# Attention block on 8 cores: batch 0 loaded and measured in quarters, and all of its v computed ahead of its first scores

## The chip, the cores and the metric

The kernel runs on the 8 cores of one Trainium2 chip. Each core takes 4 of the 32 batches and works alone; nothing is exchanged. The time of a run is that of its slowest core, in microseconds (us) of the device.

## The reference, cut to what matters

```python
# x: (32, 256, 32, 32) float32; n = 32*32 = 1024 positions, c = 256 channels
def _gn(v, G=16, eps=1e-5):              # groups along the LAST axis: 16 groups of 2
    g = v.reshape(B_, H_, W_, G, C_ // G)
    m = jnp.mean(g, axis=(1, 2, 4), keepdims=True)
    s = jnp.var(g, axis=(1, 2, 4), keepdims=True)
    return ((g - m) / jnp.sqrt(s + eps)).reshape(v.shape)

z = _gn(x).reshape(b, c, n)
q = Wq @ z + bq;  k = Wk @ z + bk;  v = Wv @ z + bv
rel = (rel_h + rel_w).reshape(c, n)
attention = softmax(q^T k + rel^T q, axis=-1)        # 1024 x 1024 per batch
out = x + (v @ attention^T).reshape(b, c, w, h)
```

## The kernel before, in words

Every product is made of three float32r products of high and low parts (hi*hi, hi*lo, lo*hi), so each quantity has a `_hi` tile, rounded by ACT, and a `_lo` tile, the difference, by DVE or POOL.

**Algebra.** The scores are z^T u with u = A^T z + r. A = Wq^T Wk is made once (`prepare_a`, 4 products in full float32). r is a bias per channel and position that comes from rel_h, rel_w and bq (`rel_in` counts their loads). Batch 0's first half of u takes it by products of a table with a 0/1 matrix of "picks" (`first_u_chunks`), all other chunks take it as an addition on DVE (`u_add`) from `r_bias`, which POOL fills (`prepare_r`) from terms that PE turns out of the table (`turn_table`).

**Stages of a batch.** Normalisation: `bn_stats` on DVE, two small products on PE that average over partitions (mean, variance), centring and scaling of z on DVE and POOL, z_hi on ACT, z_lo on DVE or POOL. Then u in 4 chunks (two halves n of the positions times two halves m of the channels) and v in 4 chunks (v(0) to v(3)), each through one of two PSUM banks `stage`, used in turn (`staging_order`, `stage_bank`, `stage_read`). Then 8 score tiles of 128 rows by 1024 columns (`score_tile`, tile 0 to tile 7): DVE takes the row maximum, ACT the exponential (`exponent`) and, after a reciprocal on DVE, the scaling (`normalise`), DVE transposes 32x32 blocks, SP moves them by DMA, and the value products (`value_product`) sum v times the transposed weights.

**What sets the order.** Every engine's program is written out by hand, and each engine runs its own strictly in order. `SLOTS` says which u and v chunks and which statistics PE does after which score tile. During batch 0 the statistics and the normalisation of batch 1 are done as well: on POOL `u_low` of the last u chunk, `centre`, `scale_z`, `z_low`; ACT's `z_high(1, 0)` stands between the exponentials of tiles 3 and 4, `z_high(1, 1)` between those of 4 and 5. Score tiles alternate between two PSUM buffers, so tile s+2 waits for the exponential of tile s.

**The start.** SP issues all loads: batch 0's x in two halves of the channels, then wq, wk, rel_h, rel_w, bq, wv, batch 1's x. PE begins with 12 products on zeros (`keep_busy`), which have no use but to occupy it.

## Time and profile before

| | |
|---|---|
| time, median of 3 runs | 255.12 us (254.97 to 256.47) |
| the profiled execution | span 255.3 us on its slowest core, core 3; no other time is given for it |
| spans of the 8 cores | 248.5 to 255.3 us |
| busy, share of the span | PE 95%, DVE 71%, ACT 53%, POOL 31% |

The span runs from the first to the last instruction of a core. PE is TensorE's matmuls, PEld its weight loads, DVE is VectorE, ACT ScalarE, POOL GpSimd, SPq SyncE's queue. A row of the timeline gives start and length in us, engine, line of the kernel, operation, what it writes and reads, the shape and how many instructions are merged; in square brackets how long the engine idled before it and what ended that. Matmuls overlap, so the cost of one is read from the distance of two starts. PEclk is the granted TensorE clock as a share of 2.4 GHz, 0.50 being 1.2 GHz.

### The profile page before, as it was taken

Reading aid. Unit: us, or ns where it says so; the run is one execution under the profiler, and the core shown is the slowest. Engines: PE = TensorE matmul, PEld = TensorE weight load, DVE = VectorE, ACT = ScalarE, POOL = GpSimd, SP = SyncE. Lnnn points to the kernel's source line nnn. Section 1 sums busy time; section 2 is a strip of 40 time slices with the busy share of each in tenths; the row PEclk is TensorE's granted clock in tenths of the full one; section 3 lists DMA queues with packets and bytes.
Section 4 is the critical chain, followed back from the end, with each engine's and each line's share of the span. In section 5 each row is a group of like instructions: output and inputs, shape, how many; then the busy total and the mean of one; then the engine's idle time right before and its main releaser. Section 6 shows DMA issues by size and latency. Waiting matters only on the chain.

```text
span 255.3 us, 3134 instructions; the slowest of 8 cores (248.5 to 255.3 us)
## 1 busy us (share of the span) xinstructions
PE 243.2 (95%) x1162; PEld 201.2 (79%) x1162; DVE 180.8 (71%) x274; ACT 135.8 (53%) x177; POOL 79.1 (31%) x72
## 2 busy tenths in 40 slices
PE   7579999999999999999999999999999999999965
PEld 5435788788888888878878887878888888888964
DVE  1644789699888819777799729686859655978241
ACT  3033565788565446475656454576637556565020
POOL 5193249863225882011125981022022000000000
PEclk9896899999999999999999999999999999999979
DMA  6710404967920720818380810909370837082931
GB/s 156 250 57 1 166 1 63 271 161 145 255 94 4 156 91 0 210 39 185 78 224 10 192 54 9 233 10 212 70 213 9 212 71 204 9 224 50 244 93 41
DMA packets 18480, 30.43 MB, mean 119 GB/s; under 512 B 4640, under 2 KB 5408, under 8 KB 18464
## 3 DMA queue, kind: packets, MB, share of 16 engines
q1 hardware_dynamic: 18464, 30.22, 46.2%
q8 instruction: 9, 0.15, 0.2%
q14 instruction: 7, 0.06, 0.1%
HBM read 9.24 MB, written 4.19 MB: 53 GB/s over the span
## 4 chain that ended last, share of the span: by engine, by line
PE 47%; POOL 14%; DVE 14%; ACT 8%; DMA 6%; issue 5%; SPq 4%; POOLq 0%; DVEq 0%
PE scores L490 19%; PE sums L518 5%; PE sums L520 5%; PE sums L519 5%; POOL rstd L1077 4%; POOL front L1082 4%; DVE pt_lo L839 3%; DMA pt_raw<-blocks 3%; ACT probs L663 3%; DVE neg_max L853 3%; DMA bq_sb<-in_L_conv_bq 3%; DVE blocks L848 3%; ACT probs L670 2%; SPq L284 2%; PE stage L449 2%
## 5 line engine op out<-in xcount | busy, mean ns | idle before, releaser
L663 ACT ACTIVATE probs<-scores,neg_max 128x1024 f32<-128x1024 f32 x32 | 35.6, 1113 | 38.1 <-DVE neg_max L853 38.1
L848 DVE STREAM_TRANSPOSE blocks<-probs 128x1024 f32<-128x1024 f32 x32 | 39.7, 1241 | 14.5 <-ACT probs L670 14.3
L839 DVE TENSOR_TENSOR pt_lo<-pt_raw,pt_hi 128x1024 fp32r<-128x1024 f32 x28 | 37.8, 1349 | 15.2 <-ACT pt_hi L655 15.2
L853 DVE TENSOR_REDUCE neg_max<-scores 128x1 f32<-128x1024 f32 x32 | 38.9, 1215 | 11.0 <-PE scores L490 10.7
L1092 POOL TENSOR_TENSOR u_lo<-u_sum,u_hi 128x512 fp32r<-128x512 f32 x14 | 19.1, 1362 | 85.4 <-ACT u_hi L633 85.2
L518 PE MATMUL sums<-pt_hi,v_hi 128*128 128x512 f32 x112 | 44.3, 396 | 0.6 <-DVE pt_lo L839 0.5
L519 PE MATMUL sums<-pt_lo,v_hi 128*128 128x512 f32 x112 | 43.7, 390 | 0.0
L520 PE MATMUL sums<-pt_hi,v_lo 128*128 128x512 f32 x112 | 43.7, 390 | 0.0
L670 ACT ACTIVATE probs<-probs,row_inv 128x1024 f32<-128x1024 f32 x31 | 35.8, 1153 | 11.6 <-DVE row_inv L858 11.5
L490 PE MATMUL scores<-z_hi,u_hi 128*128 128x512 f32 x128 | 40.0, 394 | 0.0
L490 PE MATMUL scores<-z_lo,u_hi 128*128 128x512 f32 x128 | 39.9, 393 | 0.0
L490 PE MATMUL scores<-z_hi,u_lo 128*128 128x512 f32 x128 | 39.9, 393 | 0.0
L655 ACT ACTIVATE pt_hi<-pt_raw 128x1024 fp32r<-128x1024 f32 x28 | 29.2, 1050 | 12.2 <-issue 9.3
L490 PEld LDWEIGHTS scores<-z_hi,u_lo 128*128 128x128 f32 x128 | 24.3, 190 | 5.2
L490 PEld LDWEIGHTS scores<-z_lo,u_hi 128*128 128x128 f32 x128 | 24.3, 190 | 5.2
L490 PEld LDWEIGHTS scores<-z_hi,u_hi 128*128 128x128 f32 x128 | 24.3, 192 | 5.0
L518 PEld LDWEIGHTS sums<-pt_hi,v_hi 128*128 128x128 f32 x112 | 21.1, 188 | 5.7 <-DVE pt_lo L839 0.9
L520 PEld LDWEIGHTS sums<-pt_hi,v_lo 128*128 128x128 f32 x112 | 21.0, 188 | 4.6
L519 PEld LDWEIGHTS sums<-pt_lo,v_hi 128*128 128x128 f32 x112 | 21.1, 188 | 3.9
L464 PE MATMUL stage<-wvt_hi,z_hi 128*128 128x256 f32 x64 | 18.4, 287 | 0.2 <-DVE v_lo L830 0.2
L465 PE MATMUL stage<-wvt_lo,z_hi 128*128 128x256 f32 x64 | 18.1, 283 | 0.0
L466 PE MATMUL stage<-wvt_hi,z_lo 128*128 128x256 f32 x64 | 18.1, 283 | 0.0
(114 smaller groups left out, 353.9 us busy)
## 6 DMA issues: line engine op xcount, KB each, us to landing
pt_raw<-blocks SPq DMA_DIRECT2D x64, 256.0 KB, 4.6
resid<-in_x SPq DMA_DIRECT2D x8, 512.0 KB, 5.3
out<-resid SPq DMA_DIRECT2D x7, 512.0 KB, 5.6
front<-in_x SPq DMA_DIRECT2D x4, 512.0 KB, 7.7
front<-in_x SPq DMA_DIRECT2D x2, 1024.0 KB, 6.3
out<-resid SPq DMA_DIRECT2D x4, 128.0 KB, 2.0
wq_sb<-in_L_conv_Wq SPq DMA_DIRECT2D x1, 256.0 KB, 6.6
wk_sb<-in_L_conv_Wk SPq DMA_DIRECT2D x1, 256.0 KB, 7.1
```

What stands on the lines that cost most here:

```text
L464: pe.matmul(dst, z_hi[:, z, k, pos], wvt_hi[:, k, :], start=(k == 0), stop=False)
L490: mm = pe.matmul(dst[n], w[:, k, i], m[:, z, k, half_of(n)], start=(k == 0 and w is u_hi and m is z_hi), stop=(k == KC - 1 and w is u_lo))
L518: pe.matmul(sums[:, c, :], v_hi[:, t, w], pt_hi[:, slot, j, :], start=(t == 0), stop=False)
L519: pe.matmul(sums[:, c, :], v_hi[:, t, w], pt_lo[:, slot, j, :], start=False, stop=False)
L520: mm = pe.matmul(sums[:, c, :], v_lo[:, t, w], pt_hi[:, slot, j, :], start=False, stop=(t == T - 1))
L655: act.activation(pt_hi[:, slot].rearrange("p t (m c) -> p t m c", c=2 * Q32), of_tiles(pt_raw[:, h], 2 * quarter), ACT.Copy).then_inc(pt_h ...
L663: act.activation(probs[:, s % 2, :].rearrange("p (q t r) -> p q t r", q=QUADS, r=Q32), scores[s % 2][:].rearrange("p (t r q) -> p q t r", ...
L670: act.activation(probs[:, s % 2, :], probs[:, s % 2, :], ACT.Copy, scale=row_inv[:, s % 2:s % 2 + 1]).then_inc(normed, 1)
L839: dve.tensor_tensor(lo, of_tiles(pt_raw[:, h], 2 * quarter), hi.bitcast(F32), ALU.subtract).then_inc(pt_lo_done, 1)
L848: dve.transpose(blocks[:, slot, :, :, at], probs[:, s % 2, :].rearrange("p (q t r) -> p q t r", q=QUADS, r=Q32)).then_inc(turned, 1)
L853: dve.tensor_reduce(neg_max[:, s % 2:s % 2 + 1], scores[s % 2][:], AX.X, ALU.max, negate=True).then_inc(max_done, 1)
L1092: pool.tensor_tensor(u_lo[:, m, half_of(n)], u_sum[:, c % 2, :], u_hi[:, m, half_of(n)].bitcast(F32), ALU.subtract).then_inc(u_ready, 1)
```

## The change

- **Loads.** x of batch 0 comes in four quarters (`x0_in`), each with its own semaphore; wv follows ahead of wq and wk. rel_h, rel_w and the two halves of bq are issued by ACT (`load_vectors`) once the third quarter has landed.
- **Statistics of batch 0** are taken quarter by quarter (32 `bn_stats` of half the size in place of 16) and averaged over four parts; the spread between the quarters is computed on DVE (`first_spread`), no longer on POOL.
- **Zeros.** PE does three zeros products after each quarter's landing, ahead of the mean product, and two more ahead of the variance product: 14 more than before.
- **Centring and scaling of batch 0**: DVE centres and scales half (0,0) and scales half (1,0); POOL centres the other three halves and scales two, where it scaled three before.
- **u's bias by a direct product.** The table, the picks, their rounding and `turn_table` go; eight small float32 products (`prepare_terms`) give the terms at once, and all chunks of u take `u_add` and POOL's `u_low`.
- **v ahead.** `first_v_chunk` computes v(0) and v(1) ahead of u(0) and u(1), and v(2) and v(3) behind them, all ahead of tile 0. Slots 2 to 5 of batch 0 hold no v chunk any more.

```diff
-    "first": {0: [("u", 2)], 1: [("mean", 0), ("u", 3)], 2: [("var", 0), ("v", 0)], 3: [("v", 1)], 4: [("v", 2)],
-              5: [("v", 3)], 6: [("u", 0)], 7: [("u", 1)]},
+    "first": {0: [("u", 2)], 1: [("mean", 0), ("u", 3)], 2: [("var", 0)], 3: [], 4: [], 5: [], 6: [("u", 0)],
+              7: [("u", 1)]},
...
             for k in range(KC):
-                sp.dma_start(front[:, 0, k], x_dram[0, :, k]).then_inc(x_first[0][k], 16)
+                for n in range(2):
+                    sp.dma_start(front[:, 0, k, half_of(n)], x_dram[0, :, k, half_of(n)]).then_inc(x0_in[k][n], 16)
+            sp.dma_start(wv_sb[:], w_v.rearrange("(k p) c -> p k c", p=P)).then_inc(wv_in, 16)
...
+            def prepare_terms():
 
                 pe.wait_ge(rel_in, 64)
                 pe.wait_ge(bq_spread, 2)
...
+                    for k in range(KC):
+                        pe.matmul(dst, wq_sb[:, k, w], rel_sb[:, k, :], start=(k == 0), stop=False)
+                        mm = pe.matmul(dst, wk_sb[:, k, w], bq_rows[:, k, :], start=False, stop=(k == KC - 1))
...
             keep_busy(12)
...
+            for k in range(KC):
+                for n in range(2):
+                    pe.wait_ge(x0_in[k][n], 16)
+                    keep_busy(3)
+            first_mean()
             first_var_within()
...
+            turn_wv()
+            keep_busy(2)
+            first_var_between()
+            for m in range(KC):
+                for k in range(KC):
+                    prepare_a(m, k)
+            prepare_terms()
+            for c in range(2):
+                first_v_chunk(c)
+            for c in range(2):
+                u_chunk(0, c)
+            for c in range(2, 4):
+                first_v_chunk(c)
             for b in range(B):
                 for s in range(STEPS):
                     score_tile(b, s)
-                    if b == 0 and s == 0:
-                        turn_table()
...
+            def load_vectors():
+
+                act.wait_ge(x0_in[1][0], 16)
+                act.dma_start(rel_sb[:, :, 0:H], rel_h.rearrange("a (k p) b h -> p k (a b h)", p=P)).then_inc(rel_in, 16)
+                act.dma_start(rel_sb[:, :, H:], rel_w.rearrange("a (k p) w b -> p k (a w b)", p=P)).then_inc(rel_in, 16)
+                for k in range(KC):
+                    act.dma_start(bq_sb[:, k:k + 1], b_q.rearrange("(k p a) -> k p a", p=P, a=1)[k]).then_inc(rel_in, 16)
...
+            load_vectors()
+            wv_high()
             take_root()
-            a_high()
             z_high_half(0, 0)
             z_high_half(1, 0)
-            table_high_part()
+            a_high()
+            v_high(0, 0)
             z_high_half(0, 1)
+            v_high(0, 1)
             z_high_half(1, 1)
...
+            add_four(mean, "mean")
+            first_spread()
+            centre_half(0, 0)
+            dve.wait_ge(stat_mm, 2)
+            add_four(var, "var")
+            wv_low()
             invert_root()
             scale_half(0, 0)
+            scale_half(1, 0)
+            z_low_half(0, 0)
+            z_low_half(1, 0)
+            read_terms()
             a_low()
...
-            spread_of(0)
+            centre_half(1, 0)
+            centre_half(0, 1)
             spread_bq()
             centre_half(1, 1)
```

**Order, PE at the start.** PE's program between the first zeros and the transposes of wv, as it was (`local` holds the statistics, `wk_sb,wq_sb` is the product for A, `wq_sb,rel_sb` and `wk_sb,bq_rows` that for the table):

```order
L379 MATMUL scores<-wk_sb,wq_sb 128x256 [waits wqk_in,const_ready]
L359 MATMUL stage<-local,share_mean 128x32 [waits stats_done]
L366 MATMUL stage<-local,share 128x32 [waits stats_done]
L379 MATMUL scores<-wk_sb,wq_sb 128x256 [waits wqk_in]
L373 MATMUL stage<-spread,share_mean 128x32 [waits spread_done]
L379 MATMUL scores<-wk_sb,wq_sb 128x256 [waits wqk_in] x2
L390 MATMUL scores<-wq_sb,rel_sb 64x256 [waits bq_spread,rel_in]
```

and now, from the last quarter's zeros on:

```order
L342 MATMUL scores<-zeros 128x512 [waits x0_in11]
L342 MATMUL scores<-zeros 128x512 x2
L358 MATMUL stage<-local,share_four 128x64 [waits stats_done,const_ready]
L363 MATMUL stage<-local,share 128x64
L402 MATMUL sums<-ident,wv_sb 128x128 [waits wv_in]
L402 MATMUL sums<-ident,wv_sb 128x128 x3
L342 MATMUL scores<-zeros 128x512 x2
L367 MATMUL stage<-spread,share_four 128x64 [waits spread_done]
L380 MATMUL scores<-wk_sb,wq_sb 128x256 [waits wqk_in] x4
L393 MATMUL sums<-rel_sb,wq_sb 128x64 [waits bq_spread,rel_in]
```

The mean product no longer stands behind a product that needs wk; the transposes of wv moved ahead of A, and the wait for rel and bq stands behind A and ahead of every chunk of v and u.

**Order, PE in batch 0.** PE's program from tile 2's end to tile 3 (`wvt_hi,z_hi` and its like are v's products), as it was:

```order
L373 MATMUL stage<-spread,share_mean 128x32 [waits stage_read,spread_done]
L464 MATMUL stage<-wvt_hi,z_hi 128x256 [waits stage_read,wv_split]
L465 MATMUL stage<-wvt_lo,z_hi 128x256
L466 MATMUL stage<-wvt_hi,z_lo 128x256
L464 MATMUL stage<-wvt_hi,z_hi 128x256
```

and now:

```order
L374 MATMUL stage<-spread,share_mean 128x32 [waits stage_read,spread_done]
L467 MATMUL scores<-z_hi,u_hi 128x512 [waits exp_done]
L467 MATMUL scores<-z_hi,u_hi 128x512
L467 MATMUL scores<-z_lo,u_hi 128x512 x2
L467 MATMUL scores<-z_hi,u_lo 128x512 x2
```

Tiles 3, 4, 5 and 6 follow one another with nothing between them.

**Order, POOL at the start.** POOL's program behind its constants (`bq_rows` is bq spread over columns, which the terms need), as it was:

```order
L1046 TENSOR_TENSOR away<-local,mean 128x32 [waits stage_read]
L1050 TENSOR_TENSOR spread<-away 128x32 [waits away_done]
L1029 TENSOR_TENSOR bq_rows<-bq_rows,bq_sb 128x2x32 [waits rel_in,bq_spread]
L1059 TENSOR_TENSOR front<-front,mean 128x512 x2
L1066 TENSOR_TENSOR front<-front,rstd 128x512 [waits half_centred10,rstd_done]
```

and now:

```order
L1038 TENSOR_TENSOR front<-front,mean 128x512 [waits stage_read] x2
L1011 TENSOR_TENSOR bq_rows<-bq_rows,bq_sb 128x2x32 [waits rel_in,bq_spread]
L1038 TENSOR_TENSOR front<-front,mean 128x512 [waits stage_read]
L1045 TENSOR_TENSOR front<-front,rstd 128x512 [waits half_centred01,rstd_done]
L1045 TENSOR_TENSOR front<-front,rstd 128x512 [waits half_centred11,rstd_done]
```

Two centrings stand ahead of the wait for bq now, one behind it.

## Rows read from the trace of the kernel before

**Rows 1.** Cores of the profiled execution: span, mean granted clock.

```profile
core 3: 255.3 us, clock 0.973
core 4: 252.6 us, clock 0.979
```

**Rows 2.** Core 3 by stretches: length, busy PE, PEld, DVE, ACT, POOL, clock, DMA.

```profile
12.00:13.00 1.00, 1.00 (x4) 0.82 (x4) 0.84 (x4) 0.31 (x1) 0.00 (x0) 0.50 0.74 291
22.00:23.00 1.00, 1.00 (x3) 0.50 (x2) 0.26 (x1) 0.71 (x2) 0.00 (x0) 0.50 0.00 0
```

**Rows 3.** Core 3, timeline of the start, in order of time.

```profile
1.31 5.49 PE L349 MATMUL scores<-zeros 128*128 128x512 f32 x12 [1.31 <-POOL zeros L1003]
2.91 0.54 SPq L321 DMA_DIRECT2D rel_sb<-in_L_conv_rel_h  x1
4.67 1.00 SPq L324 DMA_DIRECT2D bq_sb<-in_L_conv_bq  x2
7.82 1.64 DVE L740 BATCH_NORM_STATS2 local<-front 128x6 f32<-128x128 f32 x8 [0.71 <-DMA front<-in_x]
9.37 0.67 PE L379 MATMUL scores<-wk_sb,wq_sb 128*128 128x256 f32 x2 [2.57 <-DMA wk_sb<-in_L_conv_Wk]
9.87 0.31 PE L359 MATMUL stage<-local,share_mean 128*128 128x32 f32 x2
10.22 0.19 DVE L748 TENSOR_REDUCE mean<-stage 128x16 f32<-128x32 f32 x1 [0.75 <-PE stage L359]
13.36 0.33 POOL L1029 TENSOR_TENSOR bq_rows<-bq_rows,bq_sb 128x64 f32<-128x64 f32 x1 [1.99 <-DMA bq_sb<-in_L_conv_bq]
13.57 0.69 DVE L781 TENSOR_TENSOR front<-front,rstd 128x512 f32<-128x512 f32 x1
14.40 0.62 ACT L614 ACTIVATE z_hi<-front 128x512 fp32r<-128x512 f32 x1
18.67 0.73 PE L422 MATMUL stage<-z_hi,at_hi 128*128 128x512 f32 x2 [1.87 <-ACT z_hi L614]
```

**Rows 4.** Timeline: first product behind tile 0 on core 4, then on core 3.

```profile
24.88 0.29 PE L399 MATMUL sums<-ident_r,table_hi 64*128 64x64 f32 x1
28.71 0.29 PE L399 MATMUL sums<-ident_r,table_hi 64*128 64x64 f32 x1
```

**Rows 5.** Timeline: tile 0 of batch 1 begins, core 4, then core 3.

```profile
62.43 0.61 PE L490 MATMUL scores<-z_hi,u_hi 128*128 128x512 f32 x2
66.26 0.62 PE L490 MATMUL scores<-z_hi,u_hi 128*128 128x512 f32 x2
```

**Rows 6.** Core 3, the chain of waits in batch 0: start, us, what.

```profile
30.93 2.75 PE scores L490 x12
38.15 1.29 POOL u_lo L1092
42.80 2.92 POOL rstd L1077
48.94 1.20 ACT probs L663 x2
```

**Rows 7.** Core 0, timeline: DVE's small operations beside POOL's centring.

```profile
12.00 1.04 DVE L768 SCALAR_TENSOR_TENSOR correction<-var,guess 128x16 f32<-128x16 f32 x1
11.86 2.26 POOL L1059 TENSOR_TENSOR front<-front,mean 128x512 f32<-128x512 f32 x2
```

**Rows 8.** Core 3, timeline: where a u chunk and a v chunk begin and end.

```profile
29.27 0.50 PE L449 MATMUL stage<-z_hi,at_hi 128*128 128x512 f32 x1
30.77 0.62 PE L490 MATMUL scores<-z_hi,u_hi 128*128 128x512 f32 x2
37.99 0.36 PE L464 MATMUL stage<-wvt_hi,z_hi 128*128 128x256 f32 x1
39.51 0.63 PE L490 MATMUL scores<-z_hi,u_hi 128*128 128x512 f32 x2
```

**Rows 9.** Core 3, timeline: the second half of batch 1's z.

```profile
53.01 2.40 POOL L1086 TENSOR_TENSOR z_lo<-front,z_hi 128x1024 fp32r<-128x1024 f32 x1 [2.96 <-ACT z_hi L621]
```

251 lines of the change are left out of this document (96 added, 155 removed).

## The prediction

> **What bounds the kernel now.** I read the cores first: the slowest, core 3, has the lowest mean clock, and core 4 is 2.7 us ahead of it [rows 1]. Two rows by stretches show why core 3 is last: its clock stood at 1.2 GHz at 12 us and again at 22 us [rows 2]. Then the timeline of the start. PE ends its zeros at 6.80; the mean product comes at 9.87 though the statistics were over at 7.82 + 1.64 = 9.46; DVE has the mean at 10.22; POOL stands until bq has landed, 13.36; PE waits until 18.67 for the second half channel of z_hi, which POOL scaled last [rows 3]. From there to the end PE is nearly gapless (95% of the span). The first product behind tile 0 begins at 24.88 on core 4 and 28.71 on core 3 [rows 4], tile 0 of batch 1 at 62.43 and 66.26 [rows 5]: batch 0 takes 37.55 us on both. So the cores differ ahead of tile 0, and behind batch 0, where core 4 has 252.6 - 62.43 = 190.2 us left and core 3 255.3 - 66.26 = 189.0. Last, the chain of waits inside batch 0: though PE is busy, the chain that ends last runs through POOL's normalisation of batch 1 (u_lo 38.15, the power 42.80) into the exponential at 48.94 [rows 6]. PE has hardly any slack to this chain. That is the row on which the forecast turns.
>
> **The start, part by part.** All on core 3.
>
> *Loads and statistics.* The halves of x landed at 7.82 - 0.71 - 1.64 = 5.47 and 7.82 [rows 3], so the quarters land about 4.3, 5.5, 6.6 and 7.8. Eight bn_stats take 1.64 on 128 elements; on 64 I estimate 1.1 (between 0.82, pure halving, and 1.64). Statistics end at 8.9 (8.6 to 9.5), 0.5 earlier.
>
> *Zeros.* 12 took 5.49, or 0.43 from start to start, the rate at 1.2 GHz; a product of this shape takes 2.75 / 12 = 0.23 at 2.4 [rows 3, 6]. The twelve new ones stand ahead of the mean product: 6.7 + 12 x 0.23 = 9.4, so PE, not DVE, sets the mean; at 0.43 it would be 11.9. I take 9.4, because the granted clock had risen by then: the first product of A, at 9.37, cost 9.87 - 9.37 = 0.50 [rows 3], and zeros that go on without a gap give it no cause to fall. Mean on DVE 0.35 later as before, at 9.75 against 10.22: 0.5 gained. This holds on every core whose x lands earlier too, so those that were ahead lose their lead.
>
> *Variance and root.* Spread (two small operations), variance within, four transposes and two zeros (0.46) put the variance product at about 10.7 and the variance at 11.1. DVE now puts wv_low (a 128x512 subtraction, 0.6) ahead of the root's inverse. And POOL centres from 9.95 on, beneath the inverse. On core 0 a small operation of DVE took 1.04 while POOL centred two halves in 2.26 [rows 7]: it ended when POOL's did. rstd so comes between 13.2 (POOL then waits for bq) and 14.3 (it does not). This row is at one with the Trainium skill (SBUF — State Buffer, section "SBUF: two separate sides"), where the pair of ports of DVE and GpSimd is an exclusive lock for a whole instruction. By that rule the inverse could lose one POOL operation for each of its three steps, 3 x 1.13, and rstd would be 16.2, the whole sum 2 us longer.
>
> *z.* Both first halves are scaled on DVE, 0.69 each, and rounded, 0.62 [rows 3]: z_hi(1,0) ends 2.0 behind rstd, 15.3 to 16.3, against 18.6 before. 2.3 or more gained, the best part of the change.
>
> *A and the terms.* wk lands about 10.2 (it was there at 9.37, and wv, as large, now goes ahead of it). A is four products of 0.50 [rows 3]: 10.9 to 12.9. The terms need rel and bq. SP took from 2.91 to 5.67 to issue these four loads, and bq landed 7.7 later, 13.36, behind wq and wk [rows 3]. Now ACT issues them from 6.6 to 9.4. Landing: below, 9.4 + 2.5 = 11.9, if nothing is in their way; above, 9.4 + 7.7 = 17.1. I take 13.5, since wv, wq and wk are then through, as wq and wk were before. Eight products of 64 columns in full float32: two passes each, 0.14 a pass, 2.2 (1.1 to 4.4 at the low clock). The terms end at 13.5 + 0.3 + 2.2 = 16.0. So v(0) starts at 16.3, whichever is last.
>
> *v, u, tile 0.* From here PE has all it needs and is the bound: four v chunks at 39.51 - 37.99 = 1.52, two u chunks at 30.77 - 29.27 = 1.50 [rows 8], a tile 2.75 [rows 6]. The chains v_high, v_low, u_add, u_high, u_low (0.6, 0.7, 0.7, 0.6, 1.3) fit beneath v(2) and v(3): u_low of the second chunk ends about 25.5, when tile 0's first half is on PE. Sum 16.3 + 6.1 + 3.0 + 2.75 = 28.1. Against 28.71 on core 3: 0.6 gained; against 24.88 on core 4: **3.2 lost**. Four v chunks (6.1) were added and some 5.5 of waits, table, picks and low clock removed.
>
> **Batch 0, the other side.** It loses 4 x 1.52 for v and 0.56 for the turned table, 6.6 us of PE. Counted from tile 0's end, on core 3 before: exponential 4 at 48.94 - 28.71 = 20.2, and POOL's z_lo, which PE's u(0) of batch 1 needs, 24.3 to 26.7 [rows 6, 9]. Nothing of that chain is removed but read_terms and the turn; it starts about 0.5 earlier. So exponential 4 ends at 21.1, tile 6, which needs it, waits on PE from 18.6 on, and u(0)'s second part waits for z_lo at 26.1. Then PE is full again: 0.7 of u, tile 7 2.75, u(1) 1.4, 24 value products at 0.23 = 5.4. Batch 0 ends at 36.3 in place of 37.55: **1.2 gained out of 6.6**. The rest becomes idle PE: 1.6, 2.5 and 1.5 us in three pieces.
>
> *The clock.* Such a gap has a price: PE idled 6.80 to 9.37 and the clock stood at 1.2 GHz at 12 us; it idled 1.87 ahead of 18.67 and did at 22 [rows 2, 3]. One fall in batch 0 of about 3 us at half rate would cost 1.6, less 1.0 that tile 6 has to spare: 0.6 (0 to 3.2, two falls with no slack).
>
> **The sum.** Every core now ends tile 0 near 28.1, ends batch 0 36.3 + 0.6 later at 65.0, and core 4 has the longest rest, 190.2: 255.2. Core 3: 65.0 + 189.0 = 254.0. The profiled execution's own time is its span of 255.3, which is 0.2 over the median 255.12 of the runs; so 255.2 - 0.2 = **255.0 us**, no change. A measurement of this kernel can tell about 1%, 2.6 us, from no change. This case by itself spans 253.3 to 256.8 (rstd early and no fall; or rstd late and a fall).
>
> **Rivals.**
> *Batch 1's normalisation does not hold batch 0.* If the chain can be passed, because POOL's own steps move up as the tiles do, all 6.6 of PE come off: 255.0 - (6.6 - 1.2) = 249.6. For it: in the table PE is 95% busy and nearly every wait in batch 0 belongs to others. Against it: the row of the exponential at 48.94 already ends the chain through POOL, and POOL's chain cannot start before u(3). Half of this would be enough for over 1%. Chance 0.18.
> *The small loads come late.* They now stand on a second queue and start 3.7 us later than they did. If they land at 17.1, 7.7 behind their issue as before, the terms end at 19.6 and v starts 3.3 later, with PE idle from 12.9 to 17.4; the clock then falls under the v chunks, 1.6 more: 255.0 + 3.3 + 1.6 = 259.9, slower. It decides from a landing of 13.8 on, since from there each microsecond is one of the end. For it: PE waits for them ahead of all v and u, and POOL's centre(1,1) stands behind them. Against it: before they queued behind wq and wk. Chance 0.22. The Trainium skill (DMA: Bandwidth & Descriptors, section "Issuing engines are not separate DMA queues") says that loads started by different engines run on the same 16 DMA engines and interleave; by that the small loads share with wv, wq, wk and batch 1's x. No row here shows two queues at once.
> *The zeros keep the clock up everywhere.* If no fall comes at all on any core and rstd is early, with v at 15.5: 255.0 - 0.8 - 0.6 = 253.6, still no change. Chance 0.10.
>
> **How the numbers follow.** Forecast 0.50, chain passed 0.18, late loads 0.22, no fall 0.10. Faster by over 1% (below 252.6): the chain passed, and a fifth of the last: 0.20. Slower by over 1% (above 257.7): the late loads, less the part of them that lands between 13.8 and 16, plus the forecast's upper end: 0.21. Within: 0.59. The range goes to 251.5 below, half the way to the chain passed, and to 258.8 above, most of the way to the late loads.
>
> **What would show each step.** The mean on DVE at 9.7 to 9.8 on all cores; z_hi(1,0) ended by 16.3; the first v product within 0.3 of it or of the terms' end; tile 0 ended at 27 to 29 on every core, so a spread below 1.5 us where cores 3 and 4 alone were 3.8 apart; PE idle ahead of tile 6 with ACT's z_hi of batch 1 as the last link; batch 0 36 to 37 us from tile 0's end to batch 1's tile 0. Wrong would be: bq landed after 14, v started before 15, or tiles 3 to 7 without a gap.

## The result, and the profile of the changed kernel

The changed kernel took **259.28 us** (median of 4 runs), against 255.3 us for the kernel before on the same chip. The ratio is **1.0129** (95% interval 1.0075 to 1.0183): slower by 1.3%. The forecast was 255.0 in a range of 251.5 to 258.8; the time lies 4.3 us above it and 0.5 outside the range. Executions with several cores at a lower clock throughout count in a median but in no ratio: here one of the four, at 283.6 us, and 8 of e9's 13, among them its profiled one, of which only what lies ahead of 50 us and the four cores at full clock are used. The other three took 258.59, 258.70 and 259.87 us: by their median the time is 3.7 above the forecast and 0.1 inside the range, but no change, which was forecast, is excluded by the ratio's interval either way.

The cores first (the answer to [rows 1]): before, core 3 stood alone at 255.3 us; now seven of eight cores lie at 255.4 to 258.1.

```profile
core 3: 258.1 us, clock 0.974
core 4: 256.1 us, clock 0.987
core 7: 254.7 us, clock 1.000
```

The timeline of the start on core 3 (start, length, engine, line, operation, shape, count; in brackets the idle time before and what ended it), which answers to [rows 3]:

```profile
7.68 2.24 DVE L712 BATCH_NORM_STATS2 local<-front 128x6 f32<-128x64 f32 x16 [0.34 <-DMA front<-in_x]
8.72 0.98 ACTq L578 DMA_DIRECT2D bq_sb<-in_L_conv_bq  x2
8.82 0.53 PEld L342 LDWEIGHTS scores<-zeros 128*128 128x128 f32 x3 [0.43 <-DMA front<-in_x]
10.53 0.23 DVE L719 TENSOR_REDUCE mean<-stage 128x16 f32<-128x64 f32 x1 [0.61 <-PE stage L358]
10.84 2.30 POOL L1038 TENSOR_TENSOR front<-front,mean 128x512 f32<-128x512 f32 x2 [8.17 <-DVE mean L719]
11.06 1.05 DVE L726 TENSOR_TENSOR spread<-away 128x64 f32<-128x64 f32 x1
12.04 1.65 DVE L759 TENSOR_TENSOR front<-front,mean 128x512 f32<-128x512 f32 x1
13.62 0.21 DVE L719 TENSOR_REDUCE var<-stage 128x16 f32<-128x64 f32 x1
15.27 0.82 POOL L1011 TENSOR_TENSOR bq_rows<-bq_rows,bq_sb 128x64 f32<-128x64 f32 x1 [2.12 <-DMA bq_sb<-in_L_conv_bq]
16.24 0.41 PE L393 MATMUL sums<-rel_sb,wq_sb 128*128 128x64 f32 x2 [1.85 <-POOL bq_rows L1011]
16.64 3.13 DVE L784 TENSOR_TENSOR z_lo<-front,z_hi 128x512 fp32r<-128x512 f32 x2
17.62 3.18 POOL L1045 TENSOR_TENSOR front<-front,rstd 128x512 f32<-128x512 f32 x2
19.11 0.77 PE L413 MATMUL stage<-wvt_hi,z_hi 128*128 128x256 f32 x2
30.00 0.63 PE L467 MATMUL scores<-z_hi,u_hi 128*128 128x512 f32 x2
68.89 0.62 PE L467 MATMUL scores<-z_hi,u_hi 128*128 128x512 f32 x2
```

Read down, it shows four things. The last quarter of x lands at 8.8 (the zeros behind it start at 8.82), where all of x had landed by 7.82. DVE's square of the spread takes 1.05, where it takes 0.22 with POOL still (e13 below); it ends at 12.11, within 0.1 of the first of POOL's two centrings. PE idles 1.85 until POOL has made bq_rows, bq having landed at 15.1. And v(0) starts at 19.11, tile 0 at 30.00: before, tile 0 started at 24.60.

The stretches of core 3 (busy PE, PEld, DVE, ACT, POOL, then granted clock, DMA share, GB/s) show the clock at 1.2 GHz under the v chunks; on core 7, the only one with no fall, it stays at 2.4:

```profile
core 3: us, PE busy (x) PEld busy (x) DVE busy (x) ACT busy (x) POOL busy (x), PEclk, DMA share, GB/s
14.00:16.00 2.00, 0.39 (x2) 0.00 (x0) 1.86 (x7) 0.20 (x2) 0.73 (x1) 1.00 0.02 1
18.00:20.00 2.00, 2.00 (x11) 2.00 (x11) 2.00 (x4) 0.00 (x0) 2.00 (x2) 0.50 0.00 0
20.00:22.00 2.00, 2.00 (x11) 2.00 (x11) 0.56 (x1) 0.00 (x0) 2.00 (x3) 0.50 0.00 0
```

Last, the chain of waits of core 3 through batch 0 (start, us, what), which answers to [rows 6]:

```profile
41.52 1.28 POOL u_lo L1071
46.16 2.92 POOL rstd L1056
49.15 2.16 POOL front L1061
52.30 1.20 ACT probs L639 x2
53.54 4.61 PE scores L467 x12
```

It is the chain of before, from POOL's u_lo through the power into the exponential of tile 4 (52.30 now, 48.94 then), 5.40 later at tile 0's start and only 3.4 later here. Tile 6 stands behind it and runs partly at the low clock, 4.61 in place of 2.75.

For all kernels below I use four readings from the same timelines, means over the eight cores unless a range is given: the start of the first v product, the start of tile 0, the length of batch 0 (from the row maximum of tile 0 to that of batch 1's tile 0, median), and the number of cores whose clock fell between 8 and 30 us.

| kernel | ratio to before (95%) | v(0) | tile 0 (range) | batch 0 | fell |
|---|---|---|---|---|---|
| before | 1 | | 22.5 (21.0 to 24.6) | 40.4 | 8, at 7.6 to 10.8; one again at 20.5 |
| changed | 1.0129 (1.0075 to 1.0183) | 18.5 | 29.9 (28.7 to 31.3) | 38.7 | 7, at 16.1 to 19.7 |
| e1 loads at once | 1.0129 (1.0093 to 1.0165) | 17.8 | 30.6 (28.6 to 32.0) | 38.8 | 8 |
| e2 POOL waits | 1.0088 (1.0051 to 1.0124) | 18.9 | 29.1 (27.1 to 30.4) | 38.8 | 7 |
| e3 v in slots | 1.0080 (1.0048 to 1.0112) | | 26.1 (25.4 to 27.3) | 40.1 | 8 |
| e4 no power | 1.0047 (1.0022 to 1.0072) | 18.2 | 29.1 (27.8 to 31.1) | 38.5 | 5 |
| e5 terms behind | 1.0184 (1.0137 to 1.0232) | 16.7 | 31.2 (29.1 to 33.3) | 38.7 | 8 |
| e6 POOL quiet | 1.0100 (1.0058 to 1.0142) | 18.6 | 29.1 (26.9 to 30.1) | 38.8 | 7 |
| e7 zeros out | 1.0220 (1.0165 to 1.0275) | 19.0 | 30.1 (27.9 to 32.0) | 38.8 | 8, five of them past 16 |
| e8 combination | 1.0061 (1.0027 to 1.0094) | 15.8 | 27.0 (25.8 to 27.7) | 39.2 | 6, briefly |
| e9 fill | 1.0057 (1.0008 to 1.0107) | 18.2 | 27.7 (26.8 to 28.6) | 38.8 | 0 |
| e10 second combination | 0.9966 (0.9938 to 0.9994) | 15.6 | 26.1 (25.6 to 26.6) | 38.6 | 0 |
| e11 before, with zeros | 0.9935 (0.9890 to 0.9981) | | 22.5 (21.2 to 25.0) | 40.4 | 2 |
| e12 before, quarters | 1.0000 (0.9967 to 1.0032) | | 23.1 (22.5 to 23.7) | 40.4 | 8, at 7.8 to 10.8 |
| e13 fill and quiet | 1.0012 (0.9981 to 1.0044) | 18.0 | 27.3 (26.9 to 28.0) | 38.9 | 0 |
| e14 fill, v in slots | 1.0040 (1.0006 to 1.0075) | | 25.5 (24.7 to 26.0) | 39.6 | 7 |
| e15 before, more zeros | 0.9876 (0.9837 to 0.9916) | | 22.2 (20.8 to 23.2) | 40.4 | 0 |

### The profile page after: what moved, and what is told of

It reads as the page before. It is cut to its first block, busy times and chain, and to the rows that moved or that the text cites. A ratio compares the mean times of both kernels' runs of the same rounds, so it can differ in the third digit from the quotient of the medians.

```text
span 258.1 us, 3173 instructions; the slowest of 8 cores (254.7 to 258.1 us)
## 1 busy us (share of the span) xinstructions
PE 244.3 (95%) x1176; PEld 205.3 (80%) x1176; DVE 185.6 (72%) x289; ACT 135.1 (52%) x174; POOL 78.6 (30%) x70
## 4 chain that ended last, share of the span: by engine, by line
PE 47%; DVE 15%; POOL 13%; DMA 8%; ACT 8%; issue 5%; SPq 2%; ACTq 1%; POOLq 0%; DVEq 0%
PE scores L467 18%; PE sums L495 5%; PE sums L497 5%; PE sums L496 5%; POOL rstd L1056 4%; POOL front L1061 4%; DVE neg_max L841 4%; DVE pt_lo L827 3%; ACT probs L639 3%; DMA pt_raw<-blocks 3%; DVE blocks L836 3%; DMA front<-in_x 2%; DMA bq_sb<-in_L_conv_bq 2%; ACT probs L646 2%; SPq L280 2%
## 5 line engine op out<-in xcount | busy, mean ns | idle before, releaser
L639 ACT ACTIVATE probs<-scores,neg_max 128x1024 f32<-128x1024 f32 x32 | 35.6, 1112 | 38.7 <-DVE neg_max L841 38.7
L1071 POOL TENSOR_TENSOR u_lo<-u_sum,u_hi 128x512 fp32r<-128x512 f32 x16 | 21.5, 1348 | 95.1 <-ACT u_hi L609 95.0
L827 DVE TENSOR_TENSOR pt_lo<-pt_raw,pt_hi 128x1024 fp32r<-128x1024 f32 x28 | 37.8, 1350 | 14.3 <-ACT pt_hi L631 14.3
L841 DVE TENSOR_REDUCE neg_max<-scores 128x1 f32<-128x1024 f32 x32 | 38.9, 1216 | 10.6 <-PE scores L467 10.2
L467 PE MATMUL scores<-z_hi,u_lo 128*128 128x512 f32 x128 | 40.1, 395 | 0.0
L467 PE MATMUL scores<-z_lo,u_hi 128*128 128x512 f32 x128 | 40.1, 395 | 0.0
L467 PEld LDWEIGHTS scores<-z_hi,u_lo 128*128 128x128 f32 x128 | 24.6, 192 | 5.2
L609 ACT ACTIVATE u_hi<-u_sum 128x512 fp32r<-128x512 f32 x16 | 10.0, 624 | 8.6 <-DVE u_sum L812 8.6
L818 DVE TENSOR_TENSOR v_lo<-stage,v_hi 128x512 fp32r<-128x512 f32 x16 | 10.6, 663 | 5.2 <-ACT v_hi L616 5.2
L616 ACT ACTIVATE v_hi<-stage 128x512 fp32r<-128x512 f32 x16 | 9.4, 590 | 8.5 <-PE stage L421 6.2
```

The source lines that it names most:

```text
L467: mm = pe.matmul(dst[n], w[:, k, i], m[:, z, k, half_of(n)], start=(k == 0 and w is u_hi and m is z_hi), stop=(k == KC - 1 and w is u_lo))
L639: act.activation(probs[:, s % 2, :].rearrange("p (q t r) -> p q t r", q=QUADS, r=Q32), scores[s % 2][:].rearrange("p (t r q) -> p q t r", ...
L818: dve.tensor_tensor(v_lo[:, at, :].rearrange("p j c -> p (j c)"), bank("v", b, c)[:], v_hi[:, at, :].rearrange("p j c -> p (j c)").bitcast ...
L827: dve.tensor_tensor(lo, of_tiles(pt_raw[:, h], 2 * quarter), hi.bitcast(F32), ALU.subtract).then_inc(pt_lo_done, 1)
L841: dve.tensor_reduce(neg_max[:, s % 2:s % 2 + 1], scores[s % 2][:], AX.X, ALU.max, negate=True).then_inc(max_done, 1)
L1071: pool.tensor_tensor(u_lo[:, m, half_of(n)], u_sum[:, c % 2, :], u_hi[:, m, half_of(n)].bitcast(F32), ALU.subtract).then_inc(u_ready, 1)
```

## The experiments

**e1, the small loads at once.**

```diff
             def load_vectors():
-                act.wait_ge(x0_in[1][0], 16)
```

> The changed kernel with one wait less: ACT issues the loads of rel_h, rel_w and bq at once, not after the third quarter of x. Theory 1 (the small loads bind the start): bq lands before 12, at the latest with wv; POOL's bq_rows runs right behind its two centrings, about 13.2; PE has no idle 1.85 ahead of the terms (14.4 to 16.2 on core 3), so v(0) starts 1.5 to 2.5 earlier, and with the gap goes the first fall of the clock, another 0.7 to 1.6. Together 1.5 to 3.5 us off the end of tile 0, the whole at 256 to 258 instead of 259.3. Theory 2 (DVE is late because POOL holds it up, and the loads only stand beside that): v(0) needs z_hi(1,0), which ends at 17.3 in any case, so at most 0.5 is gained. Both: the quarters of x may land up to 1 us later, since the loads now share with them.

bq landed earlier (bq_rows at 13.8 on average instead of 15.5), the idle ahead of the terms went and v(0) started 0.7 earlier, yet tile 0 came 0.7 later and nothing was gained. Core 3:

```profile
10.34 1.11 DVE L711 BATCH_NORM_STATS2 local<-front 128x6 f32<-128x64 f32 x8 [1.66 <-DMA front<-in_x]
12.06 0.23 DVE L718 TENSOR_REDUCE mean<-stage 128x16 f32<-128x64 f32 x1 [0.61 <-PE stage L358]
18.48 0.36 PE L413 MATMUL stage<-wvt_hi,z_hi 128*128 128x256 f32 x1 [0.80 <-ACT z_hi L593]
19.95 0.39 PE L413 MATMUL stage<-wvt_hi,z_hi 128*128 128x256 f32 x1 [1.11 <-ACT z_hi L593]
```

The last quarter of x landed at 10.3 in place of 8.8 here (0.8 later on average), and statistics, mean and rstd moved with it (rstd 16.0 on average, 1.0 later). So the loads of two queues share their way: what bq gained, x lost in part. By the Trainium skill (DMA: Bandwidth & Descriptors, section "Issuing engines are not separate DMA queues") loads of different engines interleave on the same 16 DMA engines; the later landing agrees. The last two rows show the rest: PE's idle time moved behind the terms, to the wait for z_hi (0.8 and 1.1), the clock fell on all eight cores, and v(0) to tile 0 took 12.7 on average for 11.4. Theory 1, that the late loads alone cost the time, falls in this form.

**e2 and e6, POOL held back.**

```diff
+            pool.wait_ge(spread_done, 1)        # e2 and e6
             centre_half(1, 0)
             centre_half(0, 1)
             spread_bq()
+            for k in range(KC):                 # e6 alone
+                pool.wait_ge(z_lo_done[k], 1)
             centre_half(1, 1)
```

> The changed kernel with one wait more: POOL begins to centre its halves of z only when DVE has computed the spread. Theory 2 (POOL's tensor operations hold up DVE's small ones): DVE's square of the spread takes about 0.25 in place of 1.05, the variance product stands at 11.4 in place of 12.2, and the variance, the root and rstd come 0.8 earlier; POOL's centring moves 0.6 later and bq_rows is untouched, since bq lands at 15.1. Theory 1 (the small loads bind): the end of tile 0 and the total stay within 0.3 of the changed kernel's although rstd is earlier, for PE still waits for the terms. If the spread still takes 1.05 the reading of POOL as the cause is wrong.

> The changed kernel with POOL held back twice: it centres only behind DVE's spread, and it centres half (1,1) and scales (0,1) and (1,1) only behind DVE's two z_lo of the first halves. Theory 2 (a DVE operation beside a POOL operation takes as long as POOL's): the two z_lo take 1.4 together in place of 3.1 and the spread 0.25, so z_lo(1,0) ends at 17.5 to 18 in place of 19.8 and no longer stalls v(0). v(0) itself still waits for the terms, 17.6 to 19.9, so without the move of the terms tile 0 gains 0.5 to 1.5, by what v(0) and v(1) stood on z_lo and a possibly missing fall of the clock. Rival (POOL's work is what v(2) and u wait for, and holding it back costs): z_lo of half 1 later than 24 and tile 0 later by up to 1.

In e2 the variance came 1.7 earlier (11.8 against 13.6 on average) and rstd 0.9; with the centring now beneath the inverse, one small operation there took 1.02 on core 3. v(0) did not move, as it waits for the terms. Against e1, on the same chip, the total fell by 0.4%, with the intervals overlapping. e6 gave the same within its interval. The hold of POOL on DVE is real; what it is worth was unclear here, since the clock fell on seven cores in both. e13 prices it with the clock held.

**e3, v back in its slots.**

```diff
-    "first": {..., 2: [("var", 0)], 3: [], 4: [], 5: [], ...
+    "first": {..., 2: [("var", 0), ("v", 0)], 3: [("v", 1)], 4: [("v", 2)], 5: [("v", 3)], ...
```

The calls of `first_v_chunk` go, ACT's v_high and DVE's v_low move with the chunks, and PE's u(0) now waits for both z_lo.

> The changed kernel with v(0) to v(3) put back into slots 2 to 5 of batch 0; loads, quarters, zeros and the direct product for the bias stay. Theory 3 (batch 0 cannot use the 6.1 us that leave it, since POOL's normalisation of batch 1 holds it): tile 0 ends 5 to 6.5 earlier (24.5 to 27.5 by core, as u(0) then needs z_lo and a_lo, which the v chunks hid), batch 0 from tile 0's end to batch 1's tile 0 goes back from 36.1 to about 37.3, so batch 1's tile 0 comes 3.5 to 5 earlier and the whole is at 254.5 to 256. Rival (v ahead pays what it costs): batch 0 grows by 5 to 6 and the whole stays at 259 to 260.

Tile 0 came 3.8 earlier, less than the 5 to 6.5 of theory 3, since PE then idled ahead of u(0); batch 0 grew by 1.3, as theory 3 had it. So four v chunks, 6.1 of PE, cost 3.8 in this start and give back 1.3. The total gained was less than expected (0.5% against e1), and at 1.0080 the kernel is still slower than before. So v ahead is not the whole of the loss: without it, tile 0 is still 3.6 later than before.

**e4, batch 1 without its power.**

```diff
-                pool.tensor_tensor(rstd[:], var_eps[:], power[:], ALU.pow)
+                pool.tensor_tensor(rstd[:], var_eps[:], power[:], ALU.mult if nb == 1 else ALU.pow)
```

> The changed kernel with POOL's power of batch 1's variance replaced by a multiplication of the same shape (left out: the power itself, for batch 1 alone, so that rstd of batch 1 is not what it should be; the work is the same otherwise). Theory 3 (the chain u_lo, centring, power, scaling, z_hi, z_lo on POOL and ACT holds batch 0): the step of 2.92 becomes about 0.3, exponential 4 and tile 6 come 2.6 earlier, and batch 0 shrinks from 36.1 by 2 to 2.7, until PE itself is the bound again; the whole comes to 256.5 to 257.5. Rival (PE is the bound of batch 0, the gaps come from elsewhere): within 0.3 of the changed kernel.

Cores 4 of both kernels had no fall in batch 0: from the first product of tile 0 to that of batch 1's tile 0 it took 38.7 in the changed kernel and 37.3 here. So the chain through POOL does hold batch 0, but of 2.6 us cut from it 1.4 arrive on this core, and 1.0 on the average of all (37.8 for 38.8). By the row maxima of the table it is 0.2 to 0.3, as batch 1's tile 0 itself then takes 0.8 longer. The total fell more, by 0.8% against e1, but it has other parts: tile 0 started 0.8 earlier than in the changed kernel, and no clock fell in batch 0, where four did. The chain of core 4 shows what holds batch 0 then:

```profile
47.62 1.05 ACT z_hi L601
48.67 1.10 ACT probs L639 x2
51.04 1.05 ACT z_hi L601
52.17 2.39 POOL z_lo L1065
54.60 0.50 PE stage L436
```

ACT takes exponential and z_hi in a fixed order, and POOL's z_lo of batch 1 ends the wait of its first u chunk.

**e5, the terms behind v(0) and v(1).**

```diff
-            prepare_terms()
             for c in range(2):
                 first_v_chunk(c)
+            prepare_terms()
...
-            read_terms()
             a_low()
...
             v_low(0, 1)
+            read_terms()
```

> The changed kernel with the eight bias products moved behind v(0) and v(1) on PE, and DVE's copy of the terms behind v_low(0,1). The loads, and bq's landing at 15 to 16, stay. Theory 1 (PE waits for bq, 1.2 to 1.9 us ahead of the terms, and so do v and u): v(0) starts with z_hi(1,0), about 17.3 on core 3 in place of 19.1, the terms run at 20.5 to 22 on the way and u_add is not late; tile 0 starts 1.5 to 2.5 earlier, total 257 to 258 against about 259.5. Theory 2 (DVE and POOL bind the start: z_hi and z_lo are as late as the terms): v(0) starts earlier but stands on z_lo(1,0), which ends at 19.8, so 0 to 0.5 gained. Seen with the loads moved to the front, where bq no longer bound and v(0) started only 0 to 1 earlier, theory 2 is ahead.

The worst of my expectations: v(0) started 1.8 earlier and tile 0 1.3 later. v(0) now stood on z_lo, POOL being at its scaling beside it, and the low clock came all the same. Core 3:

```profile
16.89 0.35 PE L413 MATMUL stage<-wvt_hi,z_hi 128*128 128x256 f32 x1 [2.35 <-ACT z_hi L594]
19.10 0.39 PE L421 MATMUL stage<-wvt_hi,z_lo 128*128 128x256 f32 x1 [0.95 <-DVE z_lo L784]
26.82 0.69 DVE L812 TENSOR_TENSOR u_sum<-stage,r_bias 128x512 f32<-128x512 f32 x1 [1.01 <-POOL r_bias L1017]
```

And with the terms late, copy, r_bias, addition and u_hi follow one another ahead of the second v pair, which waits for its bank.

**e7, without the added zeros.**

```diff
                 for n in range(2):
-                    pe.wait_ge(x0_in[k][n], 16)
-                    keep_busy(3)
+                    pass
             turn_wv()
-            keep_busy(2)
```

> The changed kernel without its 14 added zeros products (the 12 of the start stay, which end at 6.8). Theory 4 (the zeros only put off the fall of the clock, from 8 to 15 us, as in the kernel before, where nothing of PE was late, to 16 to 24, under the v chunks): the fall comes at 7 to 15, A runs at the low clock but ends ahead of the terms, and v(0) to u(1) run at 2.4 GHz, 9.1 us in place of 10.4 to 13.5; tile 0 starts 1 to 3 earlier and the total is 257 to 258.5. Rival 1 (the zeros keep the clock up): two falls, one at 8 and one at 18, tile 0 no earlier, the total at 259.5 to 261. Rival 2: no difference. In each case the mean comes at most 0.3 earlier.

Theory 4 fell. The clock fell at 8 on every core, and on five it was at 1.2 GHz under the v chunks as well. Core 6 in its stretches, idle at 8 to 10 as the clock falls, and slow at 20 to 22:

```profile
8.00:10.00 2.00, 0.00 (x0) 0.03 (x1) 1.85 (x15) 0.00 (x0) 0.00 (x0) 0.55 1.05 320
20.00:22.00 2.00, 2.00 (x10) 1.81 (x10) 1.66 (x3) 0.00 (x0) 1.17 (x2) 0.50 0.00 0
```

So the 14 zeros do keep the clock up until 16, and are too few: they leave PE idle 1.0 to 2.5 us ahead of the terms. The 0.9% that e7 lost to the changed kernel is not explained by this alone: tile 0 came only 0.2 later on average, and the time behind batch 0 was 1.5 longer (186.2 for 184.7, means over the cores, from the row maximum of batch 1's tile 0 to the end). In the last batch the clock fell on four cores, and on two in the changed kernel.

**e9, the gap filled.**

```diff
+            keep_busy(8)
             prepare_terms()
```

> The changed kernel with 8 more zeros products on PE between A and the bias products, where PE idles 1.2 to 1.9 us waiting for bq_rows. They take 1.84 us at full clock, so they fill the gap and delay the terms by at most 0.5. Theory 5 (it is PE's idle stretch at 14.4 to 16.2 that lets the clock fall under the v chunks): no fall between 16 and 26 on most cores, v(0) to u(1) run in 9.1 to 10 us, tile 0 starts 1 to 3 earlier at 27.5 to 28.5, total 257 to 258. Rival (the fall comes from the whole stretch since 9, with its small products, or from something else): the fall comes at 16 to 18 as before, total 259.5 or up to 0.5 more. The run without the added zeros had lost 0.9%, with two falls, which speaks for theory 5.

The clearest single experiment. No core fell ahead of 50 us, and tile 0 came 2.2 earlier, 9.1 behind v(0) on five cores, the 6.1 + 3.0 of full clock. Core 3, from stretch to stretch:

```profile
14.00:16.00 2.00, 1.83 (x8) 1.14 (x7) 1.86 (x7) 0.42 (x1) 0.38 (x1) 1.00 0.06 5
18.00:20.00 2.00, 2.00 (x19) 2.00 (x19) 1.34 (x3) 0.06 (x1) 2.00 (x2) 1.00 0.04 8
20.00:22.00 2.00, 2.00 (x15) 1.74 (x14) 1.43 (x2) 1.68 (x4) 2.00 (x3) 1.00 0.00 0
```

The same stretches at full clock hold 19 and 15 products where the changed kernel had 11. Filling the gap is so worth 2.2 us at tile 0 and, by the ratios (1.0129 and 1.0057, each with 0.5% around it), about 0.7% of the kernel, some half of its loss. Cores 5 to 7 still took 10.4 from v(0) to tile 0; there v(0) stood on z_lo:

```profile
16.68 3.14 DVE L785 TENSOR_TENSOR z_lo<-front,z_hi 128x512 fp32r<-128x512 f32 x2
19.88 0.39 PE L421 MATMUL stage<-wvt_hi,z_lo 128*128 128x256 f32 x1 [0.98 <-DVE z_lo L785]
```

**e13, the gap filled and POOL quiet** (e9's edit and e6's together).

> The changed kernel with 8 zeros products ahead of the bias products (as in the fill run, 1.006) and POOL held back behind DVE's spread and first two z_lo. With the clock held, this prices POOL's hold on DVE by itself. Theory 2 (DVE beside POOL is slow, and v(0) stands on z_lo in some cores): the fill run's cores 5 to 7, where tile 0 starts 10.4 behind v(0), come down to 9.1 like its other cores, v(0) itself does not move since bq holds the terms; tile 0 starts at 27 to 27.8 in place of 26.8 to 28.6, the total 1.003 to 1.006 of before. Rival (POOL's hold matters only where z_lo or rstd binds, nowhere with the terms in front): within 0.2% of the fill run.

All cores now take 8.9 to 9.5 from v(0) to tile 0. The same operations of DVE on core 3, with nothing of POOL's beside them:

```profile
10.97 0.22 DVE L727 TENSOR_TENSOR spread<-away 128x64 f32<-128x64 f32 x1
15.62 1.29 DVE L785 TENSOR_TENSOR z_lo<-front,z_hi 128x512 fp32r<-128x512 f32 x2
17.05 1.16 POOL L1039 TENSOR_TENSOR front<-front,mean 128x512 f32<-128x512 f32 x1 [1.38 <-DVE z_lo L785]
```

0.22 for 1.05, and 1.29 for 3.13; POOL too is faster alone, 1.16 for 1.60. The Trainium skill (SBUF — State Buffer, section "SBUF: two separate sides") has the pair of ports as an exclusive lock for a whole instruction, where a DVE operation with two inputs in SBUF counts; that both engines lose when side by side agrees with it, though a pair then took 1.57 to 1.60, and not the 0.65 + 1.15 = 1.80 of the two in turn. The total is 1.0012 against 1.0057, 0.45% with overlapping intervals; of these 1.1 us the start shows 0.45 (tile 0 at 27.3 for 27.7).

**e14, the gap filled and v in its slots** (e9's edit and e3's together).

> The changed kernel with the 8 zeros products ahead of the bias products, and v(0) to v(3) back in slots 2 to 5 of batch 0. With the clock held, this prices v ahead by itself against the fill run (tile 0 at 26.8 to 28.6, batch 0 38.7 to 38.9, 1.006). Theory 3: batch 0 takes 40.0 again (1.3 more), tile 0 starts 3 to 5 earlier, about 23.5 to 25.5 (u(0) then waits for z_lo and a_lo on PE, so not all of 6.1), and the total is 2 to 3.5 us lower, 0.993 to 0.998 of before. Rival (v ahead only looked dear because the clock fell on it): tile 0 less than 1.5 earlier and the total equal to the fill run's.

Here theory 3 was too sure. Tile 0's maximum came 1.4 earlier than in e9 (29.3 against 30.7) and batch 0 took 0.8 longer: 0.5 between them, and the totals, 1.0040 and 1.0057, cannot be told apart. But this is not v alone: with the v chunks gone, PE idled in their place, ahead of u(0), and the clock fell again on seven cores. v ahead fills a wait that is there in this start, so that taking it out of e9 gained nothing clear, while with the gap open it gained 0.5% (e3 against e1). What it costs with a clock that holds both ways is not shown.

**e8 and e10, combinations.** e8 is e5's and e6's edits with v(2) and v(3) in slots 4 and 5. e10 has the edit below, with e6's, and DVE's and ACT's steps moved to match:

```diff
+            keep_busy(6)
+            first_v_chunk(0)
             prepare_terms()
-            for c in range(2):
-                first_v_chunk(c)
+            first_v_chunk(1)
             for c in range(2):
                 u_chunk(0, c)
-            for c in range(2, 4):
-                first_v_chunk(c)
+            first_v_chunk(2)
...
-    "first": {..., 5: [], ...
+    "first": {..., 5: [("v", 3)], ...
```

> Three edits of the changed kernel together: the terms behind v(0) and v(1), POOL held back as in the run beside it, and v(2) and v(3) put into slots 4 and 5 of batch 0, where PE idles ahead of tile 6. By theory 3 (batch 0 is held by POOL's normalisation of batch 1 and has 2 to 5 us of PE free) batch 0 stays at 38.7 (first maximum to the first of batch 1) or grows by at most 0.6, and the start loses 3.0 for the two chunks; by theories 1 and 2 another 2 to 3 go from the start. Tile 0 starts at 24 to 26, and the total is 253 to 254.5, at or below the kernel before. If v(2) and v(3) cost batch 0 what they take from the start (grows to 40 or more), theory 3 is wrong for them and the total is 256 to 257.

> The best order that the runs so far point to: POOL held back behind DVE's spread and first z_lo, the terms between v(0) and v(1) (in the combination run the serial path terms, copy, r_bias, u_add, u_hi, u_lo left PE idle 2.1 ahead of tile 0), v(2) behind u(1) to fill that idle, only v(3) in batch 0 (slot 5, ahead of tile 6), and 6 zeros products between A and v(0). Theory 3: batch 0 at 38.7 to 39.0. Theories 1 and 2: tile 0 starts at 25 to 26.5 on all cores, the combination run's 25.8 to 27.7 less 0.5 to 1. Total 253 to 255.5 against the kernel before's 255 to 256: equal or up to 0.7% faster, and 1.5% faster than the changed kernel. If bq lands after v(0)'s end (17.5) the terms hold v(1) and all is as the combination run, 1.006.

e8 was slower than expected, and batch 0 grew by 0.5: the serial path behind the late terms left PE idle 1.9 to 2.1 ahead of tile 0, and six clocks fell. e10 came out as foreseen: tile 0 at 25.6 to 26.6, no fall ahead of 243 us, 0.9966. All eight spans lie within 251.4 and 253.6. The changed kernel's idea, with its start put right, is a little faster than the kernel before as it stood, and 0.9% slower than that kernel with its own gaps filled (e15 below).

**e11 and e15, the kernel before with zeros.**

```diff
             keep_busy(12)
+            for k in range(KC):
+                pe.wait_ge(x_first[0][k], 16)
+                keep_busy(6)
...
+            keep_busy(4)                # e15 alone
             prepare_table()
             turn_wv()
+            keep_busy(4)                # e15 alone
             first_u_chunks()
```

> The kernel before with 12 more zeros products, six behind the landing of each half of x, ahead of A and the mean product. Theory 5 (zeros that bridge PE's idle 6.8 to 9.4 keep the clock up): the fall at 8 to 16, which every core of the kernel before shows, goes; A, the table and the first u chunks run at 2.4 GHz; tile 0 starts 0.5 to 1.5 earlier (by core 20.5 to 23.5), total 254 to 255, 0.3 to 0.5% faster. Rival (the start is bound by bq's landing, POOL and DVE, where the clock plays no part, and the fall only moves to 16 and beyond): no change or up to 0.5% slower.

> The kernel before with the 12 zeros products behind x's two halves (0.9935 as measured) and 4 more ahead of the table and 4 ahead of the first u chunks, where PE idled 1.1 to 1.6 in two places; in the run without these, the two cores with the lowest clock at the start (a fall at 14 and one at 18) were the slowest. Theory 5: no core shows a fall ahead of 30 us, tile 0 starts at 21 to 23.5 on all, and the total is 0.988 to 0.993 of before. Rival (the eight new products stand in the way of the table on cores whose bq is early, 0.9 to 1.8 us): tile 0 0.5 later on those, total 0.993 to 0.997.

e11 gained 0.65% although tile 0's mean start did not move, against theory 5's 0.5 to 1.5. Two cores fell, at 14.3 and 18.7: the second started tile 0 last, at 25.0, the first at 23.1, among the others, and its clock fell once more in the last batch. They were the slowest, 253.5 and 254.8; the cores without a fall ended at 248.2 to 251.3. The profiled execution took 256.57 us, no less than the kernel before (256.21), so its trace does not show the gain; the median of all of e11's twelve, 255.25, is 0.4% below. With the idle stretches filled as well, e15 is **the fastest kernel of all, 0.9876, 252.51 us** and 1.2% below the kernel before, by zeros alone:

```profile
core 0: 250.3 us, clock 1.000
core 3: 249.7 us, clock 1.000
core 7: 249.0 us, clock 1.000
```

That the zeros do it is shown by the ratio; how they do it is not. Of the 2.4 us by which the mean span fell, only 0.4 are gained ahead of batch 1 (tile 0 at 22.2 for 22.5), and 2.0 behind it (183.8 on average, 185.8 before). Fewer clocks fell in the last batch, one for three, but the cores without such a fall were 1.7 shorter too (183.5 for 185.2), and nothing was tried there.

**e12, the kernel before with x in quarters.**

```diff
-                sp.dma_start(front[:, 0, k], x_dram[0, :, k]).then_inc(x_first[0][k], 16)
+                for n in range(2):
+                    sp.dma_start(front[:, 0, k, half_of(n)], x_dram[0, :, k, half_of(n)]).then_inc(x_first[0][k], 16)
...
-                        dve.wait_ge(x_first[nb][k], 16)
+                        dve.wait_ge(x_first[nb][k], 32 if nb == 0 else 16)
```

> The kernel before with the load of each half of batch 0's x issued as two DMAs; DVE waits for both, and nothing else differs. It shows what quartering does to the landing. Theory 6 (the issue on SP, 0.45 for each DMA, and the smaller pieces put the end of x and all that is queued behind it later): the last of x lands 0.3 to 1 later than the 7.4 to 8.1 of the kernel before, bq 0.9 later, so the mean comes 0.3 to 1 later and the total is 0 to 1 us up. Rival (quartering costs nothing and the mean of the changed kernel is late for its 32 statistics): x lands as before, total unchanged within 0.3.

DVE's last eight statistics started at 8.0 to 8.9 instead of 6.4 to 8.1, and ended at 10.0 on average instead of 8.9:

```profile
8.01 1.64 DVE L741 BATCH_NORM_STATS2 local<-front 128x6 f32<-128x128 f32 x8 [2.33 <-DMA front<-in_x]
```

So quartering the load costs 1.1 us of landing (the last of x at 8.35 on average, 7.26 before). In the changed kernel, which takes them quarter by quarter, the statistics end at 9.85 on average, and what this loses is what the freed mean product gains: the mean came at 10.5 on average, 10.3 before. In e12 tile 0 came only 0.6 later and the total did not move; what hid the other half was not followed up.

## Why the prediction was wrong

What failed is the sum for the start. It put the end of tile 0 at 28.1, and core 3 had it at 32.8. Three of its terms were too small, the mean, the variance and bq's landing, and one stood at nothing: the clock under the v chunks. By its own steps:

- **Quarters and mean: wrong.** It let the quarters land evenly, the last at 7.8 as all of x before, the statistics end at 8.9 and the mean at 9.75. Measured on core 3: 8.8, 9.92 and 10.53. It took the landing of a load cut in two for that of the whole (e12: 1.1 later). The zeros' price (0.23 each, clock up) was right.
- **Variance at 11.1: wrong, by 2.5.** 0.8 of it is the late mean; the rest is POOL. The prediction cited [rows 7], a small operation that ended with POOL's, and applied it to the inverse alone. In fact POOL's centring starts with the mean and held up the square of the spread (1.05), which the variance product needs, and DVE's own centring (1.65), which stands ahead of DVE's reading of it. The inverse then ran freely, 0.2 a step, and the 16.2 of an inverse held up at each step did not come; the result for rstd, 15.0 to 15.2 on core 3, is still past its 14.3. e2 and e13 show it. z_hi(1,0) ended at 17.3, not 16.3.
- **bq at 13.5: wrong.** It landed at 15.1. The bounds (11.9 to 17.1) held it, and 5.9 from issue to landing was nearer to the 7.7 of before than the value taken; ACT also issued 1.1 later than assumed, as the third quarter landed at 7.6. v(0) started at 19.11 on core 3 and 18.5 on average, for 16.3. The rival of the late loads decided "from a landing of 13.8 on"; its condition was met on every core (bq_rows at 14.9 to 16.3), as was the prediction's own sign of being wrong, a landing after 14. Its 259.9 is nearly the measured time, in part by luck: it had the landing at 17.1 and v 3.3 late for that alone, where 15.1 was measured and the rest came from POOL and from a longer path to tile 0. But its remedy, read from it, is not one (e1, e5): behind the loads stand POOL and the clock.
- **From v(0) to tile 0 in 9.1: right for PE, wrong for the clock.** The term was measured exactly where the clock held and v(0) did not wait for z_lo (five cores of e9). In the changed kernel it took 11.4 on average: 1.3 on z_lo held by POOL on some cores, the rest at 1.2 GHz. The prediction placed one fall, in batch 0, at 0.6; the falls of 3.4 to 6.8 us at half rate under the v chunks it had in a rival only, though it named the same gap's price twice in [rows 2, 3]. The two faults together put the end of tile 0 at 32.8 on core 3, for 28.1.
- **Batch 0: right.** 36.3 foreseen from tile 0's end, 36.9 with the price of a fall, 36.1 measured on core 3 with one fall in it, 1.3 to 1.6 gained out of 6.6, the idle ahead of tile 6 with ACT's exponential behind POOL's chain, as [rows 6] said. A second fall in batch 0 came on four cores.
- **The longest rest: too long, by 1 to 2.6.** It took core 4's 190.2 for the changed kernel too. That core's rest is now 256.1 - 68.53 = 187.6, and core 3's, which set the end, 258.1 - 68.89 = 189.2. In the kernel before, core 4's clock fell in the last batch, 0.83 over 240 to 250 (same columns as the stretches above; the second row lies behind PE's last product, so its low clock costs nothing):

```profile
core 4: us, PE busy (x) PEld busy (x) DVE busy (x) ACT busy (x) POOL busy (x), PEclk, DMA share, GB/s
240.00:250.00 10.00, 7.31 (x48) 7.14 (x48) 4.11 (x6) 1.70 (x2) 0.00 (x0) 0.83 0.24 67
250.00:254.00 4.00, 0.00 (x0) 0.00 (x0) 0.00 (x0) 0.00 (x0) 0.00 (x0) 0.74 0.17 38
```

  In the changed kernel that core had no such fall, and core 3 had one:

```profile
244.00:254.00 10.00, 7.88 (x54) 7.71 (x53) 3.43 (x5) 2.00 (x2) 0.00 (x0) 0.83 0.33 104
```

  The two cores of the changed kernel with this fall had rests of 188.8 and 189.2, the other six 186.7 to 187.6. A fall that one execution shows on one core is no property of that core.
- **From the span to the median: wrong by 1.4.** The profiled execution's time is 259.87 with a span of 258.1, 1.8 over it, 0.6 over the median 259.28 and 1.2 over 258.70. The prediction took 0.2 off its span. With these 1.8 the execution profiled before was some 2 us slower than its own median; its core 3, with two falls in the start, was probably not typical.

The sum, for core 3: start +4.7, batch 0 -0.8 (36.1 for 36.3 + 0.6), rest -1.0, together the 2.9 from 255.2 to 258.1; the step to the median +1.4; in all 4.3. To the 258.70 the step is +0.8 and the whole 3.7.

That the cores would lie closer was right, 254.7 to 258.1 where 248.5 to 255.3 had been, but tile 0 starts 2.6 apart (3.6 before), and the prediction had it end within 1.5. Of the loss, the filled gap gives back 0.7% (e9), POOL's hold 0.45% (e13), the order of terms and v another 0.5% (e10); each number has an interval of 0.3 to 0.5% around it, and neighbours overlap, so the split is rough; that the three together lead from 1.013 to 0.997 is clear of the noise. How much v ahead would cost with a clock that holds both ways stays open, for e14's clock did not.

## What to carry to other kernels

Before moving work into a start, write down where TensorE would stand idle, and try products on zeros in those stretches: here 20 of them were worth more (1.2%) than the whole redesign, though most of that gain came behind the start and is not explained. Keep a small DVE operation on the critical path from standing beside a POOL operation on SBUF (here 1.05 for 0.22); letting POOL wait cost nothing that could be seen in e13. And cutting or adding loads ahead of the first one that is needed is not free, whichever engine issues them: it made x land 0.8 to 1.1 us later here, even where the total did not move. Last, give the kernel before the same remedy before judging a redesign: the best form of this one loses to it by 0.9%.
